# Attention over keys: the products of two key tiles issued together in every odd step, with four probability buffers

## The edit

`PR` gets a fourth buffer, and the buffers go round over the tiles of all batches without a break: buffer (13 n + t) mod 4, freed by the tile four back. Products are issued in odd steps only: step 1 has tile 0, step 3 tiles 1 and 2, and so on to step 11 with tiles 9 and 10; tiles 11 and 12 come together after step 12. The scores and the other work of each step keep their order.

```diff
-        PR = [sb(f"PR{i}", [P, NPAIR * P], F32) for i in range(3)]
+        PR = [sb(f"PR{i}", [P, NPAIR * P], F32) for i in range(4)]
...
         def p_buf(b, t):
-            return (t + b.par) % 3
+            return (b.n * KT + t) % 4
 
         def p_before(b, t):
 
-            if t >= 3:
-                return t - 3, 0
-            return max(s for s in range(KT) if (s + 1 - b.par) % 3 == (t + b.par) % 3), 1
+            tile = b.n * KT + t - 4
+            return divmod(tile, KT) if tile >= 0 else None
...
                     for t in range(KT):
-                        s, before = p_before(b, t)
-                        if b.back >= before:
-
-                            act.wait_ge(pv_done, (b.n - before) * KT + s + 1)
+                        before = p_before(b, t)
+                        if before is not None:
+
+                            n, s = before
+                            act.wait_ge(pv_done, n * KT + s + 1)
...
                         for n in uses[:first]:
                             key_use(q, r, n)
-                        if t >= 1:
-                            products(b, t - 1)
+                        if t % 2:
+                            for before in range(max(t - 2, 0), t):
+                                products(b, before)
                         if t == 2 and q is None:
                             spread_totals(prev, ring[3])
                         for n in uses[first:]:
                             key_use(q, r, n)
-                    products(b, KT - 1)
+                    for before in (KT - 2, KT - 1):
+                        products(b, before)
```

## The program it belongs to

```python
q = _split_heads(Q @ W_Q + b_Q)               # Q = layernorm(x): 32 x 64 x 256
k = _split_heads(K @ W_K + b_K)               # K = V = ctx: 32 x 1601 x 256
v = _split_heads(V @ W_V + b_V)
scores = jnp.einsum('bhqd,bhkd->bhqk', q, k) * inv_sqrt_dk
weights = jax.nn.softmax(scores, axis=-1)
out = jnp.einsum('bhqk,bhkd->bhqd', weights, v)
x = x + out.transpose(0, 2, 1, 3).reshape(B, S, D_MODEL) @ W_O + b_O
```

## Where the time went without the edit

| | before |
|---|---|
| time, median of 3 runs | 1782.7 us (1781.05 to 1784.05) |
| the profiled execution's own time | 1782.2 us |
| its span | 1780.4 us |
| TensorE matmul busy | 1602.9 us (90%) |
| TensorE weight load busy | 1154.2 us (65%) |
| VectorE busy | 1144.0 us (64%) |
| ScalarE busy | 981.3 us (55%) |
| products (L855): matmuls, busy | 13312, 284.6 us |
| scores (L839): matmuls, busy | 3328, 255.2 us |
| mean granted TensorE clock | 0.962 |

### Profiler output for the unedited kernel

One profiled execution on the slowest core, in us unless ns is written; L12 is line 12 of the kernel. 1 busy time (PEld: TensorE's weight loads), 2 busy tenths in 40 slices (PEclk: granted clock), 3 DMA queues, 4 the chain that ended last, 5 costly groups with the idle time before them and its releaser, 6 DMA issues. The chain is left out here.

```text
span 1780.4 us, 53770 instructions
## 1 busy us (share of the span) xinstructions
PE 1602.9 (90%) x23612; PEld 1154.2 (65%) x23612; DVE 1144.0 (64%) x2221; ACT 981.3 (55%) x1721; POOL 266.4 (15%) x221
## 2 busy tenths in 40 slices
PE   4499999999999999999999999999975588888887
PEld 2256677666666766666766666666653477777776
DVE  6466665666666566666556666655684678777871
ACT  4356666666666666666666666666543244444442
POOL 0422111112211111211111121111001011111100
PEclk9799999999999999999999999999987799999999
DMA  5663344444334444433444433343322000000000
GB/s 175 160 181 99 99 111 118 117 121 125 99 99 113 117 113 118 131 99 99 117 119 118 129 109 99 99 117 78 81 64 72 0 7 7 6 6 7 1 6 12
DMA packets 82265, 158.00 MB, mean 89 GB/s; under 512 B 39504, under 2 KB 47968, under 8 KB 81264
## 3 DMA queue, kind: packets, MB, share of 16 engines
q1 hardware_dynamic: 82032, 154.57, 32.2%
HBM read 67.43 MB, written 8.39 MB: 43 GB/s over the span
## 5 line engine op out<-in xcount | busy, mean ns | idle before, releaser
L645 DVE TENSOR_REDUCE mx<-ring 128x1 f32<-128x512 f32 x768 | 478.4, 682 | 74.1 <-PE ring L811 74.1
L594 ACT ACTIVATE PR<-sc 128x512 f32<-128x512 f32 (+1 forms) x832 | 451.4, 596 | 88.6 <-PE sc L839 88.4
L528 POOL TENSOR_TENSOR cTl<-ctx_w,cTh 128x1024 f16<-128x1024 f32 x120 | 198.9, 1657 | 939.1 <-ACT cTh L554 912.4
L855 PE MATMUL out_ps<-PR,V 128*32 128x64 f32 x13312 | 284.6, 222 | 3.0
L640 DVE SCALAR_TENSOR_TENSOR Kl<-ring,bk_c,Kh 128x512 f16<-128x512 f32 (+1 forms) x256 | 162.1, 634 | 192.1 <-ACT Kh L572 192.1
L855 PEld LDWEIGHTS out_ps<-PR,V 128*32 128x32 f32 x13312 | 212.4, 109 | 112.6 <-issue 87.6
L572 ACT ACTIVATE Kh<-ring,bk_c 128x512 f16<-128x512 f32 (+1 forms) x256 | 152.1, 595 | 235.4 <-PE ring L789 233.0
L811 PE MATMUL ring<-KS,QS 96*128 96x512 f16 x768 | 246.7, 382 | 16.7 <-DVE mx L645 5.9
L839 PE MATMUL sc<-QS,KS 128*128 128x128 f16 (+1 forms) x3328 | 255.2, 219 | 0.6 <-ACT PR L594 0.3
L839 PEld LDWEIGHTS sc<-QS,KS 128*128 128x128 f16 (+1 forms) x3328 | 217.5, 99 | 54.4 <-issue 1.2
L802 PE MATMUL ring<-wvh,cTh 128*128 128x256 f16 (+1 forms) x832 | 227.5, 273 | 1.6 <-DVE Kl L640 1.6
(11 more groups left out here) (179 smaller groups left out, 1779.6 us busy)
## 6 DMA issues: line engine op xcount, KB each, us to landing
ctx_w<-in_ctx_T SPq DMA_DIRECT2D x32, 1601.0 KB, 7.3
KS<-Kh SPq DMA_DIRECT2D x512, 100.1 KB
KS<-Kl SPq DMA_DIRECT2D x256, 100.1 KB
QS<-q_rows SPq DMA_DIRECT2D x32, 192.0 KB, 3.2
q_rows<-qh SPq DMA_DIRECT2D x16, 256.0 KB, 4.7
xN<-in_x SPq DMA_DIRECT2D x4, 512.0 KB, 5.6
q_rows<-ql SPq DMA_DIRECT2D x8, 256.0 KB, 4.9
out_dram<-res SPq DMA_DIRECT2D x8, 256.0 KB, 2.1
```

The source lines that it names most:

```text
L528: pool.tensor_tensor(cTl[n % 2][:, :, w], ctxT[n % 2][:, :, w], cTh[n % 2][:, :, w], ALU.subtract).then_inc(ctx_split, 1)
L594: act.activation(PR[p_buf(b, t)][0:m, 512 * (j % 2):512 * (j % 2) + 512], sc[j % SC][0:m, :], ACT.Exp).then_inc(exped, 1)
L645: dve.tensor_reduce(mx[:, p, g:g + 1], bank[:, :], AX.X, ALU.max).then_inc(out_ring["B"], 1)
L855: last = pe.matmul(out_ps[32 * j:32 * j + 32, e, o, :], with_ones(b.par, t, h, r), PR[p_buf(b, t)][0:r, TQ * h:TQ * h + TQ], start=(t == 0 ...
```

## On the chip

New time over old: 1.0046, so close to no change.

The change made the kernel slower: 1791.23 us (median of 5 runs, 1786.31 to 1792.11) against 1782.25 us (5 runs, 1779.46 to 1784.05), a ratio of 1.0046 with a 95% interval of 1.0029 to 1.0064. The profiled execution took 1786.31 us, its span is 1784.5 us.

What follows compares the result with a forecast made beforehand. The prediction took TensorE to bound the attention stage. From 1782.7 us it took 44 for passages and 6 for exponentials and added 10 for ring waits: 1743 us, range 1729 to 1765.

Steps and rivals of the forecast that it cites:

- TensorE sets the pace: Attention stage, about 100 to 1345 us: TensorE busy 196.49 of 200 us, so what it loses or gains counts in full.
- A passage, into a block of products and out of it, costs 0.23 us: Attention stage: each block of 32 products takes 0.68 us, 0.45 of it products; going in and out costs about 0.23 us.
- Six passages a batch: Attention stage: 13 blocks of products a batch become 7, so 192 passages fall away over 32 batches, worth 44 us.
- The wait for exponentials, 6 us back: Attention stage: older tile's products hide part of the wait for the newer tile's exponentials, about 20 us; 6 us gained.
- New waits in steps without products, 10 us: Even steps: TensorE comes sooner to a ring bank DVE still reads; about 0.05 us in each of 192, 10 us lost.
- VectorE's free third: Attention stage: DVE (VectorE) has over a third of its time free, which speaks against a time of about 1787 us.
- The stated way to the slower side: Even steps: ring 0.23 us plus evictions' banks 0.05 us each, 54 us against 50 gained, about 1787 us; chance slower 0.04.

Runs made afterwards that it cites:

- the relieved kernel before: Kernel before the change, with fewer transfers of key rows and maxima over a quarter of the scores: 1751.49 us, ratio 0.9839 to the kernel before.

## Looking back

### Why the prediction missed: the gain was there and three longer waits took it back

**The main cause.** The saving is real: TensorE goes in and out of the products five times fewer a batch, and that is worth 1.20 us of 38.9. But the products of the even steps had covered waits of TensorE for other things, and without them these waits show: they grew from 1.00 to 2.41 us a batch, 0.44 of it a wait for transfers of key rows (step 2), 0.32 for maxima (step 4) and 0.64 for a chain over ScalarE and VectorE (step 7). The batch is 0.20 us longer, and the kernel took 1791.23 us against 1782.25 (ratio 1.0046, 1.0029 to 1.0064). The traces and the runs show each part. With fewer transfers of key rows the changed kernel took 1766.69 us. With that, with maxima over a quarter of the scores, and with tile 5's products back in step 6, it took 1717.76 us, 33.7 us less than the old order of products under the same two reliefs (1751.49 us); 29 of them are the batches, 36.93 us each against 37.88.

**TensorE sets the pace: right, but read too far.** The profile showed it busy for 196.49 of 200 us, and from that the prediction took every gain between its instructions as a gain in time. The idle 3.5 us were the clue: measured by the distances between starts, TensorE waited 1.00 us a batch for a transfer and for ring banks. Wherever it already waits, or comes only just after what releases it, an earlier arrival is not a gain: it turns into a longer wait.

**A passage, into a block of products and out of it, costs 0.23 us: right.** It was worked out from one block (0.68 us, less 32 x 14 ns) and measured as 0.24. The Trainium skill, TensorEngine Tiling (Array Packing), section Key Properties, says that changing the tiling mode drains TensorE. The trace agrees in that both ends of a block cost: about 0.09 us ahead of the first product and 0.14 us behind the last, beyond the spacing.

**Six passages a batch: one too many.** The prediction counted 13 blocks that become 7. Step 12 has one ring use, and the rule that splits a step's uses puts it ahead of the products, so tile 11's products already stood right ahead of tile 12's. Blocks were 12 in effect, and five passages fell away: 37 us of gain (31 x 1.20), not 44.

**The wait for exponentials, 6 us back: nothing.** The prediction took 6 of 20 us from hiding the wait for the newer tile's exponentials. The only such wait that TensorE itself felt is the one in step 12: the products of tile 12 start 0.26 us after the last of tile 11 and pause for 0.27 us halfway, where 0.04 is usual. It is the same before and after, since that pair stood together before. The row that the prediction used counts idle time of the weight load, 20.5 us in the stage. 13 of them are step 12's and stayed; the other 7.5 did go, but TensorE had felt nothing of them, as the matmuls ahead were still feeding.

**New waits in steps without products, 10 us: the step that failed.** The prediction put them at 0.05 us for each even step, for the ring alone. They came to 1.41 us a batch, 44 us in all: 30 us for ring banks and 14 us for the transfers, a wait that the sum did not have. Three things were overlooked:

- It argued from VectorE's free third. Load is no measure of a wait: in step 7 VectorE had been idle for 1.39 us before the operation that TensorE waited for. A chain of fixed length, from the first key product over ScalarE (0.69 us) and VectorE (0.75 us) to the second, ended just as TensorE had finished the work in between. Without the 0.68 us block of products in between, TensorE waits 0.69 us there, and 0.05 us less in step 6: 0.64 more in all. Maxima over a quarter of the scores left this wait as it was. The products of tile 5 put back in step 6 of the changed kernel took it away, though 0.32 us came up in step 8 in its place (1783.6 us).
- The order of ring uses was not read step by step. In step 4 four maxima, whose reductions follow each other on VectorE every 0.61 us, now stand together, and TensorE needs the first one's bank again at once: 0.32 us. Around steps 9 and 10 there is such a wait too, but it was there before (0.68 us, now 0.69). The prediction read one row of ring waits, 15.1 us in the stage; a second, 13.5 us, stood beside it.
- The transfers were not looked at. A queue issues 13 of them between a batch's last scores and the first maxima matmul that needs them, in the next batch's step 2, and TensorE arrived in step 2 just about when they had landed. This wait went from 0.27 to 0.71 us a batch, and leaving out a third of the key rows' transfers took all 0.71 us away. The Trainium skill, Perfetto Trace Analysis, section DMA Optimizations, suggests spreading transfers over the engines that can issue them if making the descriptors is what binds; no run here tried it.

**The stated way to the slower side** was that each even step runs into the ring, 0.28 us a step, for 1787 us. That is within 5 us of what came, but in good part by chance. The waits came in three places of unequal size and not in each of six steps, and most of them (0.44 us of transfers and 0.64 of the fixed chain, of 1.41) were no matter of VectorE's load; and 54 us against a gain of 50 happens to leave nearly what 44 against 37 does. It was given a chance of 4%, because VectorE's load seemed to speak against it; what would have decided was to follow the next use of each bank, and the transfers, in the five even steps.

**What stays open.** The batches explain 6 to 7 us of the 9 us between the medians. Two things differ between executions of one kernel and can make up the rest. One is the wait for transfers: the kernels that have it spread over 6 to 10 us, and three of the four kernels without it over 1.6 to 2.9 us. The other is the granted clock in the last batch: it stood at 0.50 there for 10.2, 13.7 or 20.5 us, and over the eight traces the batch took from 35.3 to 41.4 us (38.5 before, 35.3 in the changed kernel, 41.3 in the relieved kernel before, whose executions spread over 6.5 us). What decides how long it stays there, these traces do not show. The changed kernel's trace is that of its fastest execution (1786.31 us). How both stood in the executions without a trace is not known. The clock of the last batch does not touch the saving and the waits above, which are read from batches 3 to 27. The growth of the wait for transfers is less sure: with the fourth buffer and its rotation alone, the products in their old places, it was 0.45 us a batch in one trace against 0.27, though that kernel took only 1.0008 of the time before (0.9996 to 1.0020). So up to 0.18 of the 0.44 us may be the execution or the rotation. No order of ring uses suited to the coupled products was tried.

### What to carry to other kernels

Before work is taken out of a place in a busy engine's queue, follow each of the next instructions back to what releases it, and note how long before it that was done: the smallest of these margins is the most by which the work behind the place can come earlier. In step 7 there was none: before the change the key product already started 0.06 us behind the end of the operation that releases it, as it does now where it waits. Such margins lie in chains of fixed length (a bank's eviction over two engines, a queue of transfers) and do not show in the other engines' load. Where a block covers such a wait, leaving it there can be worth more than the passage it costs: with the other waits relieved, tile 5's products back in step 6 took the kernel from 1730.87 to 1717.76 us. Whether moving other long work to these places keeps the whole saving was not tried.

### What the runs showed of the hardware that was not expected

- Going from full-width matmuls into 32-column products and out again costs TensorE 0.24 us, at a granted clock of 1.00 in the profile's stretch; where the products of two tiles follow each other, those of a tile (32) take 0.47 us.
- The queue issues transfers of key rows (100.1 KB each) mostly 0.64 us apart, but some take over 1 us more, the longest record 2.05 us. In the changed kernel the distance from the last value product to the first maxima matmul was so between 0.1 and 2.0 us, batch by batch; with 4 of 12 transfers left out it was 0.11 us in every batch.
- A wait that is removed can uncover another one: with the 0.69 us in step 7 gone, 0.32 us came up in step 8, a wait for maxima, as it was gone with shorter reductions.
- In the last batch, which has no key side of later batches beside it, the granted clock stood at 0.50 for 10.2, 13.7 or 20.5 us, and the batch took 35.3 to 41.4 us. Over a whole kernel that is up to 6 us between two traces, as much as the batches lost by the change.
